# Macaron block on eight cores: four chunks' gated products held unweighted in SBUF and weighed by GpSimd, nine weight remainders on GpSimd, all orders laid anew

## The diff under test

The gated products of chunks 0 to 3 are written by VectorE to SBUF buffers of their own instead of back into PSUM, and GpSimd multiplies them there by the routing weights; the VectorE step "weigh it" is gone. The up product's bank is then free once gate times up is done. GpSimd makes the remainders of pieces 1, 2, 3, 4, 7, 10, 13, 16 and 19 (before: 1 and 2). The first third of the first weight piece is loaded ahead of the third row tile. The four order lists are new throughout; their heads are shown.

```diff
 PE_ORDER = [
...
-    ("warm", 9), ("warm", 10), ("turn", "1", 1), ("turn", "1", 2), ("part", 0), ("logits",), ("part", 1), ("part", 2), ("U", 0), ("G", 1), ("U", 1),
-    ("spread",), ("G", 2), ("U", 2), ("G", 3), ("D", 0), ("U", 3), ("G", 4), ("U", 4), ("D", 1), ("U", 5), ("G", 5), ("D", 2), ("G", 6), ("D", 3),
+    ("warm", 9), ("warm", 10), ("turn", "1", 1), ("part", 0), ("turn", "1", 2), ("part", 1), ("part", 2), ("logits",), ("U", 0), ("G", 1), ("U", 1),
+    ("G", 2), ("U", 2), ("spread",), ("G", 3), ("U", 3), ("G", 4), ("U", 4), ("D", 0), ("G", 5), ("D", 1), ("U", 5), ("G", 6), ("D", 2), ("U", 6),
...
 DVE_ORDER = [
...
-    ("turn", "1", 2), ("tops",), ("gate it", 0), ("route",), ("gate it", 1), ("up it", 0), ("weigh it", 0), ("split lo", 3), ("up it", 1),
-    ("weigh it", 1), ("gate it", 2), ("lo it", 0), ("up it", 2), ("weigh it", 2), ("split lo", 4), ("gate it", 3), ("lo it", 1), ("split lo", 5),
+    ("turn", "1", 2), ("gate it", 0), ("tops",), ("up it", 0), ("gate it", 1), ("route",), ("gate it", 2), ("up it", 1), ("up it", 2), ("gate it", 3),
+    ("up it", 3), ("split lo", 5), ("lo it", 0), ("gate it", 4), ("split lo", 6), ("lo it", 1), ("gate it", 5), ("lo it", 2), ("stats", "1", 3),
...
 POOL_ORDER = [
-    ("stats", "1", 0), ("stats", "1", 1), ("stats", "1", 2), ("first lo", 0), ("first lo", 1), ("pool lo", 1), ("first lo", 2), ("pool lo", 2),
-    ("gate it", 3), ("gate it", 4), ("gate it", 5), ("stats", "1", 3), ("gate it", 6), ("gate it", 7), ("gate it", 8), ("gate it", 9),
+    ("stats", "1", 0), ("stats", "1", 1), ("first lo", 0), ("stats", "1", 2), ("first lo", 1), ("pool lo", 1), ("pool lo", 2), ("pool lo", 3),
+    ("first lo", 2), ("gate it", 0), ("pool lo", 4), ("gate it", 1), ("gate it", 2), ("gate it", 3), ("gate it", 4), ("pool lo", 7), ("gate it", 5),
+    ("gate it", 6), ("pool lo", 10), ("stats", "1", 3), ("gate it", 7), ("gate it", 8), ("pool lo", 16), ("gate it", 9), ("gate it", 10),
...
-EARLY = 3
+EARLY = 4
...
+        unweighted = [alias(f"unweighted{n}", [P, FT], *at) for n, at in enumerate(
+            (("prob_lo", FT * 8), ("prob_lo", FT * 12), ("prob_hi", 0), ("prob_hi", FT * 4)))]
...
+        def glu_of(m):
+            return unweighted[m] if m < EARLY else u_slots[m % U_SLOTS][:, 0:FT]
...
-            for t in (FRONT[0], FRONT[2]):
-                sp.dma_start(X[:, t, :], x[t]).then_inc(x_in[t], 16)
+            sp.dma_start(X[:, FRONT[0], :], x[FRONT[0]]).then_inc(x_in[FRONT[0]], 16)
             for n, arrived in enumerate(first_in):
                 sp.dma_start(w_in[:, 0, third(n)], w_chunks[0][:, third(n)]).then_inc(arrived, 16)
+                if n == 0:
+                    sp.dma_start(X[:, FRONT[2], :], x[FRONT[2]]).then_inc(x_in[FRONT[2]], 16)
...
                 elif name == "U":
-                    wait(pe, h_lo_done, m - U_SLOTS + 1)
+                    if m - U_SLOTS < EARLY:
+                        wait(pe, glu_done, m - U_SLOTS + 1)
+                    else:
+                        pe.wait_ge(h_lo_done, m - U_SLOTS + 1)
...
                 elif name == "hi it":
-                    act.wait_ge(glu_done, m + 1)
+                    if m < EARLY:
+                        act.wait_ge(weighted, m + 1)
+                    else:
+                        act.wait_ge(glu_done, m + 1)
...
                     if m < EARLY:
                         v.drain()
-                        v.tensor_tensor(u, u, hid[:, m % 2, 0:FT], ALU.mult).then_inc(mid_done, 1)
                     else:
-                        dve.wait_ge(weighted, m + 1 - EARLY)
-                        v.tensor_tensor(u, u, hid[:, m % 2, 0:FT], ALU.mult).then_inc(glu_done, 1)
-                elif name == "weigh it":
-                    m, = at
-                    u = u_slots[m % U_SLOTS][:, 0:FT]
-                    dve.wait_ge(*is_taken(("spread",)))
-                    v.drain()
-                    v.tensor_tensor(u, u, spread, ALU.mult).then_inc(glu_done, 1)
+                        dve.wait_ge(weighted, m + 1)
+                    v.tensor_tensor(glu_of(m), u, hid[:, m % 2, 0:FT], ALU.mult).then_inc(glu_done, 1)
...
                 elif name == "gate it":
                     m, = at
-                    pool.wait_ge(*is_taken(("spread",)))
-                    pool.wait_ge(gated, m + 1)
-                    h = hid[:, m % 2, 0:FT]
+                    if m == 0:
+                        pool.wait_ge(*is_taken(("spread",)))
+                    if m < EARLY:
+                        pool.wait_ge(glu_done, m + 1)
+                        h = unweighted[m]
+                    else:
+                        pool.wait_ge(gated, m + 1)
+                        h = hid[:, m % 2, 0:FT]
                     tt(h, h, spread, ALU.mult).then_inc(weighted, 1)
```

More of the change, by code:

```diff
@@ L76 @@
     ("warm", 0), ("warm", 1), ("warm", 2), ("warm", 3), ("warm", 4), ("warm", 5), ("warm", 6), ("warm", 7), ("turn", "1", 0), ("warm", 8),
-    ("warm", 9), ("warm", 10), ("turn", "1", 1), ("turn", "1", 2), ("part", 0), ("logits",), ("part", 1), ("part", 2), ("U", 0), ("G", 1), ("U", 1),
[6 rows of a table removed]
-    ("begin up", 1), ("gate", 1), ("up", 1), ("turn", "a", 0), ("turn", "a", 1), ("qkv", 0), ("qkv", 1), ("hidden", 0), ("kt", 0), ("begin gate", 2),
[5 rows of a table removed]
-    ("down", 1), ("st", 1, 2, 0), ("st", 1, 2, 1), ("st", 1, 3, 0), ("begin gate", 4), ("begin down", 2), ("gate", 4), ("down", 2), ("av", 1, 2, 0),
@@ L91 @@
[L91 to L94, removed]
[8 rows of a table removed]
@@ L103 @@
[L103 to L106, removed]
@@ L107 @@
-    ("gate", 15), ("begin up", 14), ("down", 12), ("up", 14), ("begin down", 13), ("hidden", 14), ("begin up", 15), ("down", 13), ("begin gate", 16),
-    ("up", 15), ("gate", 16), ("begin down", 14), ("down", 14), ("hidden", 15), ("begin up", 16), ("begin gate", 17), ("up", 16), ("gate", 17),
-    ("begin up", 17), ("hidden", 16), ("begin down", 15), ("up", 17), ("down", 15), ("hidden", 17), ("begin down", 16), ("down", 16),
+    ("warm", 9), ("warm", 10), ("turn", "1", 1), ("part", 0), ("turn", "1", 2), ("part", 1), ("part", 2), ("logits",), ("U", 0), ("G", 1), ("U", 1),
[6 rows of a table added]
@@ new lines @@
+    ("begin up", 1), ("turn", "a", 0), ("gate", 1), ("up", 1), ("turn", "a", 1), ("qkv", 0), ("qkv", 1), ("kt", 0), ("hidden", 0), ("begin gate", 2),
[6 rows of a table added]
+    ("back", 1, 0), ("av", 1, 2, 1), ("up", 4), ("begin gate", 5), ("av", 1, 3, 0), ("av", 1, 3, 1), ("gate", 5), ("back", 1, 1), ("hidden", 4),
+    ("begin up", 5), ("up", 5), ("turn", "y", 1), ("down", 2), ("proj", 1), ("begin down", 3), ("down", 3), ("begin down", 4), ("turn", "2", 1),
+    ("hidden", 5), ("begin gate", 6), ("logit", "2", 1), ("gate", 6), ("down", 4), ("qt", 2, 1, 0), ("begin down", 5), ("down", 5), ("begin gate", 7),
[9 rows of a table added]
@@ new lines @@
+    ("av", 2, 3, 3), ("begin gate", 11), ("back", 2, 1), ("gate", 11), ("turn", "y", 2), ("begin up", 11), ("hidden", 10), ("proj", 2),
+    ("begin down", 9), ("up", 11), ("down", 9), ("begin down", 10), ("turn", "2", 2), ("hidden", 11), ("begin up", 12), ("begin gate", 12),
+    ("logit", "2", 2), ("gate", 12), ("down", 10), ("up", 12), ("begin gate", 13), ("gate", 13), ("begin down", 11), ("down", 11), ("begin gate", 14),
+    ("hidden", 12), ("gate", 14), ("begin up", 13), ("up", 13), ("begin gate", 15), ("gate", 15), ("hidden", 13), ("begin up", 14), ("up", 14),
@@ L110 @@
+    ("begin down", 12), ("down", 12), ("hidden", 14), ("begin up", 15), ("up", 15), ("begin gate", 16), ("gate", 16), ("begin up", 16),
+    ("begin down", 13), ("up", 16), ("hidden", 15), ("begin gate", 17), ("down", 13), ("gate", 17), ("begin up", 17), ("hidden", 16),
+    ("begin down", 14), ("up", 17), ("down", 14), ("begin down", 15), ("hidden", 17), ("down", 15), ("begin down", 16), ("down", 16),
     ("begin down", 17), ("down", 17),
@@ L113 @@
 ACT_ORDER = [
-    ("first hi", 0), ("turn", "1", 0), ("whole", "1", 0), ("turn", "1", 1), ("turn", "1", 2), ("whole", "1", 1), ("whole", "1", 2), ("split hi", 1),
-    ("first hi", 1), ("first hi", 2), ("tanh", 0), ("tops",), ("split hi", 2), ("split hi", 3), ("tanh", 1), ("spread",), ("split hi", 4),
[8 rows of a table removed]
-    ("turn", "a", 1), ("qkv", 0), ("ksplit", 0), ("qkv", 1), ("hidden", 0), ("kt", 0), ("ksplit", 1), ("qsplit", 1, 0), ("gate", 2), ("kt", 1),
-    ("qt", 1, 0, 0), ("qsplit", 1, 1), ("turn", "a", 2), ("hidden", 1), ("qt", 1, 1, 0), ("qt", 1, 0, 1), ("qkv", 2), ("e", 1, 0, 0), ("e", 1, 0, 1),
@@ L126 @@
-    ("ksplit", 2), ("kt", 2), ("e", 1, 1, 0), ("split hi", 25), ("gate", 3), ("hidden", 2), ("e", 1, 1, 1), ("gather", 1, 0), ("qt", 1, 1, 1),
-    ("hidden", 3), ("qsplit", 2, 0), ("e", 1, 2, 0), ("e", 1, 2, 1), ("qsplit", 2, 1), ("gate", 4), ("e", 1, 3, 0), ("e", 1, 3, 1), ("gather", 1, 1),
-    ("hidden", 4), ("gate", 5), ("turn", "y", 1), ("turn", "2", 1), ("hidden", 5), ("whole", "2", 1), ("qt", 2, 0, 0), ("gate", 6), ("top", "2", 1),
```

(45 more changed lines are left out.)

## What the kernel has to compute

```python
# x: (4, 512, 256); 32 experts of width 96, top 8; 16 heads of 16, 4 key/value heads
x = x + 0.5 * ffn(layernorm(x))
x = x + attn(layernorm(x))              # rope, causal, grouped keys
x = x + 0.5 * ffn(layernorm(x))
# ffn(h): every expert is computed for every token
probs = softmax(h @ gate_w.T); top 8 kept and normalised -> routing (T, 32)
out = einsum('te,eth->th', routing, (silu(h @ Wg) * (h @ Wu)) @ Wd)
```

## Where the time went without the edit

| | |
|---|---|
| time, median of 3 runs | 249.42 us (249.42 to 249.53) |
| the profiled execution's own time | 249.97 us |
| its span, slowest core (5) | 248.2 us |
| spans of the eight cores | 242.9 to 248.2 us |
| TensorE busy | 224.1 us (90%) |
| VectorE busy | 171.9 us (69%) |
| ScalarE busy | 110.5 us (45%) |
| GpSimd busy | 64.7 us (26%) |
| chain that ended last | PE 59%, DVE 23%, ACT 6%, issue 5%, DMA 2%, POOL 2% |

### One profiled run, no edit

One profiled execution on the slowest core, in us unless ns is written; L12 is line 12 of the kernel. 1 busy time (PEld: TensorE's weight loads), 2 busy tenths in 40 slices (PEclk: granted clock), 3 DMA queues, 4 the chain that ended last, 5 costly groups with the idle time before them and its releaser, 6 DMA issues.

```text
span 248.2 us, 3736 instructions; the slowest of 8 cores (242.9 to 248.2 us)
## 1 busy us (share of the span) xinstructions
PE 224.1 (90%) x1286; PEld 189.2 (76%) x1286; DVE 171.9 (69%) x406; ACT 110.5 (45%) x231; POOL 64.7 (26%) x66
## 2 busy tenths in 40 slices
PE   5799789999899999967989989999889987999995
PEld 1599788999899899956757847877556756888875
DVE  2447996978998675577888486567996687455351
ACT  2634574723381532127376842343178962231220
POOL 7252124333324334230022022042020022044120
PEclk9657999999999999998999999999999999999999
DMA  6999980000000000000010001000000000000000
GB/s 142 289 327 314 346 292 7 0 3 0 0 3 0 0 4 1 0 0 3 0 42 3 3 0 42 3 0 0 1 3 0 0 0 4 0 21 3 0 0 21
DMA packets 5618, 11.64 MB, mean 47 GB/s; under 512 B 736, under 2 KB 2400, under 8 KB 5600
## 3 DMA queue, kind: packets, MB, share of 16 engines
q1 hardware_dynamic: 5168, 11.14, 14.4%
q10 hardware_dynamic: 432, 0.26, 0.4%
HBM read 11.14 MB, written 0.26 MB: 46 GB/s over the span
## 4 chain that ended last, share of the span: by engine, by line
PE 59%; DVE 23%; ACT 6%; issue 5%; DMA 2%; POOL 2%; DVEq 1%; SPq 0%; ACTq 0%; POOLq 0%
DVE w_lo L779 4%; PE g_ps L446 3%; DVE bank L937 3%; DVE prob_lo L779 3%; PE g_ps L448 3%; PE g_ps L447 3%; PE acc L464 3%; PE t_ps L427 3%; PE acc L465 3%; PE acc L466 3%; PE u_ps L434 2%; PE acc L516 2%; PE acc L515 2%; PE acc L514 2%; DMA w_in<-in_w 2%
## 5 line engine op out<-in xcount | busy, mean ns | idle before, releaser
L1011 POOL TENSOR_TENSOR hid<-hid,R 128x512 f32<-128x512 f32 x18 | 24.3, 1354 | 101.4 <-DVE hid L818 86.9
L1003 POOL TENSOR_TENSOR hid<-hid,spread 128x384 f32<-128x384 f32 x21 | 25.0, 1189 | 53.4 <-DVE hid L793 53.4
L670 ACT ACTIVATE hid<-g_ps 128x384 f32<-128x384 f32 x24 | 11.8, 491 | 33.8 <-PE g_ps L448 32.6
L779 DVE TENSOR_TENSOR w_lo<-w_in,w_hi 128x768 fp32r<-128x768 f32 x21 | 24.8, 1213 | 0.0
L649 ACT ACTIVATE h_hi<-t_ps 128x512 fp32r<-128x512 f32 (+1 forms) x26 | 14.7, 565 | 20.8 <-PE t_ps L427 15.4
L779 DVE TENSOR_TENSOR prob_lo<-prob,prob_hi 128x512 fp32r<-128x512 f32 x24 | 19.0, 801 | 6.8 <-ACT prob L763 6.8
L446 PE MATMUL g_ps<-xt_hi,w_hi 128*128 128x384 f32 (+1 forms) x52 | 19.2, 369 | 4.9 <-DVE hid L793 4.7
L683 ACT ACTIVATE hid<-g_ps 128x512 f32<-128x512 f32 x18 | 10.8, 599 | 24.5 <-PE g_ps L436 20.6
L649 ACT ACTIVATE w_hi<-w_in 128x768 fp32r<-128x768 f32 (+1 forms) x26 | 19.4, 789 | 3.6 <-DMA w_in<-in_w 3.6
L464 PE MATMUL acc<-w_hi,h_hi 128*128 128x256 f32 x72 | 20.9, 291 | 0.0
L514 PE MATMUL acc<-w_hi,h_hi 128*128 128x256 f32 x72 | 20.2, 280 | 0.0
(11 more groups left out here) (208 smaller groups left out, 622.8 us busy)
## 6 DMA issues: line engine op xcount, KB each, us to landing
w_in<-in_w SPq DMA_DIRECT2D x23, 384.0 KB, 12.9
X<-in_x SPq DMA_DIRECT2D x3, 128.0 KB, 4.2
w_in<-in_w SPq DMA_DIRECT2D x3, 128.0 KB, 5.5
qkv_in<-in_qkv SPq DMA_DIRECT2D x1, 384.0 KB, 15.7
qkv_in<-in_proj SPq DMA_DIRECT2D x1, 256.0 KB, 3.0
mask<-in_mask SPq DMA_DIRECT2D x1, 256.0 KB, 2.6
out_y<-X SPq DMA_DIRECT2D x2, 128.0 KB, 1.7
X<-in_x ACTq DMA_DIRECT2D x1, 128.0 KB, 3.4
```

Of the source, the lines that this page charges most:

```text
L779: return v.tensor_tensor(dst, src, hi.bitcast(F32), ALU.subtract)
L1003: tt(h, h, spread, ALU.mult).then_inc(weighted, 1)
```

## Expected

TensorE was taken as the front's limit, with VectorE its feeder and no more than 7.6 us of waits to win back there. Sum: 249.4 - 2.0 - 0.6 + 1.0 = 247.8 us, range 245.4 to 250.6.

## On the chip

Run time went down by 1.3%.

The kernel took 246.22 us (median; 249.42 before), ratio 0.9866 with a 95% interval of 0.9847 to 0.9885: 3.3 us faster by the ratio, where 1.6 us was forecast. The profiled execution took 245.78 us, its slowest core's (core 1) span 244.0 us. One more execution took 265.83 us, with the cores of one die at a granted clock of 0.80 to 0.90, and is left out, as are such executions of every version.

The account below looks back on a forecast made before the run.

Parts of the forecast that it names:

- the orders behind the front are shuffled with the same work in them; I give them nought: All engines' order lists after the first layer's 24 chunks: same work reordered, 0 us gained, with an error of 1.5 us.
- The bank waits: Front: of TensorE's 4.7 us waiting for VectorE to free the gate bank, 2.0 us come back.
- The new waits: Front: 1.0 us charged for new waits, with chunk 4's gate needing a remainder that stands behind chunk 0's weighing.
- The one that was named: Chunk 4's gate in the front: it needs a remainder behind chunk 0's weighing, ready at about 28 us.
- VectorE as the feeder: Front: VectorE feeds TensorE; the change takes three weighings (1.7 us) and seven weight remainders (8.4 us) from it.
- One count: Front: GpSimd gets four weighings, beside seven remainders of 1.83 us.
- GpSimd stretches VectorE: Front: VectorE's remainders, 945 ns undisturbed and up to 1783 ns, are stretched by overlap with GpSimd, paying back part of the relief.
- The start: Kernel start: 0.6 us of the 2.9 us wait for the first normalised rows come back, first gate parts no longer behind logits.
- The strongest way to the other side: Front: GpSimd's remainders late for chunks 4, 7, 10, each some 1.5 us, ending at 251.3 us; slower by over 0.2%: 0.27.

## Afterwards

### Why the prediction was right in direction and wrong in size

**The step that failed: "the orders behind the front are shuffled with the same work in them; I give them nought".** That shuffle is the main cause of the outcome: it gave 2.7 to 3.3 us of the 3.3, beyond even the error of 1.5 us that the prediction allowed for it. The front is the first layer's 24 chunks, up to about 98 us. With the old front kept and only the four lists behind it replaced, the kernel took 246.4 us (ratio 0.9869), as fast as the whole change (246.22 us, 0.9866). With the new front and the old lists behind it, it took 249.42 us (0.9973; the kernel before took 249.71 us beside these two). From chunk 23's up product to the last down product every version with all the new lists took 143.4 to 143.8 us and those with the old ones 146.2 us. The same work on each engine is no reason for nought where TensorE still stands idle: the profile before showed it 90% busy, and on its core 4 TensorE was idle 8.2 us up to chunk 23's up product and 15.3 us behind it. TensorE's named waits from there to the end sum to 12.2 us on core 4 before and to 11.0 us on core 5 after. Three kinds of them changed most (us in total, times, longest), before and then after:

```profile
PE bank L427 <- DVE rows L849: 1.9, 2, 1.7
...
PE bank L427 <- DVE rows L968: 1.2, 2, 1.0
...
PE t_ps L427 <- DVE hid L823: 0.2, 1, 0.2
```

```profile
PE u_ps L439 <- DVE hid L827: 1.4, 1, 1.4
...
PE bank L432 <- DVE rows L972: 0.7, 1, 0.7
PE acc L432 <- DVE rows L853: 0.6, 1, 0.6
```

And these are some of the longest single ones, before and then after, from the timeline (start, length, work [idle before it, and what ended it]):

```profile
108.36 0.41 PE L427 MATMUL bank<-const,rows 128*128 128x128 f32 x2 [1.67 <-DVE rows L849]
...
116.17 0.36 PE L603 MATMUL bank<-kt,qt 128*128 128x256 f32 x1 [1.09 <-ACT qt L649]
...
145.85 0.44 PE L639 MATMUL acc<-const,mask 68*128 68x68 f32 x4 [0.77 <-ACT mask L649]
...
204.97 0.41 PE L427 MATMUL bank<-const,rows 128*128 128x128 f32 x2 [0.97 <-DVE rows L968]
```

```profile
105.69 0.50 PE L439 MATMUL u_ps<-w_hi,xt_hi 128*128 128x512 f32 x1 [1.42 <-DVE hid L827]
...
143.45 0.45 PE L644 MATMUL acc<-prob_hi,V 128*68 128x512 f32 x1 [0.87 <-DVE prob_lo L790]
...
202.94 0.41 PE L432 MATMUL bank<-const,rows 128*128 128x128 f32 x2 [0.66 <-DVE rows L972]
```

No single wait explains the 2.5 us: TensorE's waits for VectorE's rows that it has to transpose shrank from 3.1 to 1.3 us, the one for a gated product grew from 0.2 to 1.4, and the net over all is 1.2 us of named waits. The other 1.3 us is not traced to a cause: nearly all of it lies in time that the profile counts as busy (133.4 us before, 132.2 after, for the same steps), where the ends of matmuls are modelled. The gain comes in three like shares. With only the first stage behind the front on new lists, 0.7 us was kept to the end and the kernel took 247.77 us (ratio 0.9942); of the whole gain the second attention gives 0.9 us and the last units 0.8. Which engine's list does it was not tested.

**The bank waits, too small and then cancelled.** TensorE waited 4.7 us for VectorE to free the bank of the gate product, and the prediction took back 2.0 us of it. The mechanism was right and the waits fell to 0.4 us. But the stretch that most of them stood in, from chunk 2's up product to chunk 23's, went from 74.4 to 75.1 us, with about 0.5 us of spread (the matmuls that lay out the routing weights) moved into it; without that it is unchanged within 0.2 us.

**The new waits, the other mis-sized term.** The prediction charged 1.0 us for new waits of TensorE in the front; they came to 4.0 us. The one that was named came as described: chunk 4's gate began at 27.4 us on the slowest core after waiting 1.3 us for GpSimd's remainder (28 us forecast). Not seen were 1.8 us for the fourth tile's rows, normalised later in the new list, and 0.9 us for the remainders of the hidden values.

**VectorE as the feeder: right.** With five of the nine remainders back on VectorE the kernel took 250.31 us, by the ratios 4.0 us more than the kernel after; with the four weighings on it 247.64 us, 1.1 us more. These are prices within the new lists: the old front, which had all but two of the remainders on VectorE, is as fast from chunk 2 to 23. What the offload took from the gate bank's waits (4.3 us), the new waits (4.0 us) took back; whether other lists around the same offload would keep it was not tested. One count was wrong and moved no term: GpSimd got three weighings more, not four, since it had chunk 3's already.

**GpSimd stretches VectorE: right, and it reached further.** The prediction read the weight remainders of up to 1783 ns, against 945 ns undisturbed, as overlap with GpSimd. The remainders of the hidden values that now come from SBUF were stretched too: on core 1 they took 1.29 us (median), those from PSUM 0.55 us.

The Trainium skill, "SBUF — State Buffer", section "SBUF: two separate sides", says that a VectorE instruction with two inputs in SBUF and a GpSimd instruction that reads SBUF exclude each other. By that rule, the trace agrees: on core 1, 1286 ns is the median with both inputs in SBUF, and 543 to 558 ns the whole range of those with one input in PSUM.

**The start, a small term, likely more.** The prediction took back 0.6 us at the start, since the first gate parts no longer stand behind the router's logits. With the old start alone put back (the row tiles' loads and TensorE's first steps) the kernel took 247.68 us, by the ratios 1.4 us more, give or take 0.9. TensorE's wait for the first normalised rows, 2.9 us on the slowest core before and 2.0 on core 4, was 1.4 us on the slowest core after. The start differs from core to core by 4 us in one execution, so this stays loose.

**The strongest way to the other side**, GpSimd's remainders late by 1.5 us each for chunks 4, 7 and 10 in turn, happened for chunk 4 alone: no wait for those of 7 and 10 appears.

All in all the forecast of 1.6 us was put together from the front, where 0.1 to 0.7 us came (the new front with old lists behind it and with new ones), and left out the part where 2.7 to 3.3 us came (the new lists behind the new front and behind the old one). The direction came out as forecast, but mostly for another reason, and that the total lay within the range given was partly luck.

### What to carry to other kernels

When a change rewrites the order of every engine's work, price the order by itself, stage by stage: sum the waits of the limiting engine in each stage, also in those where no operation changes. Here that engine waited 12.2 us in the stretch behind the front, and new lists took 2.5 us off it. And compare versions between marks of equal work (here two up products and the last down product): spans of whole cores, whose start alone differs by 4 us, hide which part has moved.

### What the runs showed of the hardware

The recorded clock can miss a slow stretch. On core 5 of the kernel after, the window 15 to 20 us shows a granted clock of 1.00 with 17 matmuls, and core 3 the same clock with 27. The lengths of the matmuls on those two cores tell them apart:

```profile
15.00:20.00 5.00, 5.00 (x17) 1.00 0.99 336
...
L451 PE MATMUL g_ps<-xt_hi,w_hi x2: 522/522/522, 17.2 to 18.2; 128*128 128x384 f32 x2
```

```profile
15.00:20.00 5.00, 4.63 (x27) 1.00 1.01 336
...
L451 PE MATMUL g_ps<-xt_hi,w_hi x3: 336/337/412, 14.8 to 17.4; 128*128 128x384 f32 x3
```

Core 5 of the kernel before, in the same window, has a record of 0.50 and matmuls of this shape as long:

```profile
15.00:20.00 5.00, 5.00 (x19) 0.50 0.99 336
...
L448 PE MATMUL u_ps<-xt_hi,w_lo x2: 522/522/522, 17.2 to 18.2; 128*128 128x384 f32 x2
```

Matmuls of 522 ns start 0.32 us apart, those of 337 ns 0.17 us apart: about half the rate, the lower level of 1.2 GHz, under a record of 1.00. On core 1 of the kernel after the same matmuls took 522 ns in that window too. Its cores 1 and 5 reach chunk 2 at 22.3 and 22.1 us, cores 2 and 3 at 18.6 and 18.3 us, and the two slow starters are the slowest cores of the run (244.0 and 243.9 us). The Trainium skill, "TensorE: Matmul & The Clock Gate", section "Seeing it yourself", warns that the clock's trace events on this chip have been seen to be unreliable; this trace agrees.

In all eight traces, on all cores, a VectorE subtraction of 128x384 with one input in PSUM took 0.54 to 0.56 us, whether GpSimd worked beside it or not. With both inputs in SBUF and GpSimd at work it took up to 1.37 us on core 1 of the kernel after, and up to 1.74 us in the version with the weighings on VectorE. Here a place in PSUM shielded VectorE from GpSimd.
